# Unused matmuls in the first turns of a decoder layer, another order of the down products, and one low part on another engine

### Which function is being tuned?

```python
x = x + attention(layernorm(x))       # 16 heads of 128, 4 key/value heads, rotary, window of 128
x = x + cross(layernorm(x))           # fp8-rounded batch matmul with the context
x = x + experts(layernorm(x))         # 32 experts, top 4

def experts(x):
    rw, sel = top_k(softmax(x @ router_w.T), 4)
    for e in range(32):
        h = silu(x @ gate_w[e].T) * (x @ up_w[e].T)
        out += weight_of(e) * (h @ down_w[e].T)
```

### Which lines change?

It does three things. A new function issues matmuls whose result nobody reads, on weights already in place, into a bank that is not in use yet; it is called with 1, 4, 4, 2, 2 and 0 matmuls at six places ahead of work for which TensorE waits, two of them before the first turn and four in turns 0 to 2. A down product waits for h_hi alone, does its six matmuls with h_hi, then waits for h_lo and does the three with h_lo. And the low part of the fifth chunk's up weights is made by GpSimd, in the order of its other low parts, and no longer by VectorE.

```diff
+BRIDGE_KEY, BRIDGE_QUERY, BRIDGE_TURN, BRIDGE_PROBS, BRIDGE_ROWS, BRIDGE_SCORES = 1, 4, 4, 2, 2, 0
...
-    low_on_dve = {(c, DOWN) for c in range(TURN_CHUNKS, CHUNKS)} | {(4, UP)}
+    low_on_dve = {(c, DOWN) for c in range(TURN_CHUNKS, CHUNKS)}
...
+                def bridge(times):
+
+                    for _ in range(times):
+                        nc.tensor.matmul(acc_ps[:].rearrange("p a n -> p (a n)"), w_piece("wk", 0)[:, 0, 0:P], w_piece("wk", 0)[:, 0, :],
+                                         start=True, stop=True)
...
                 query(0, 1)
+                bridge(BRIDGE_KEY)
                 key(1)
+                bridge(BRIDGE_QUERY)
                 query(1, 0)
...
+                    if turn == 2:
+                        bridge(BRIDGE_ROWS)
                     if turn >= 2:
                         normed(turn + 2, 1)
+                    if turn == 1:
+                        bridge(BRIDGE_PROBS)
                     transposes(turn - 1, 0)
+                    if turn == 2:
+                        bridge(BRIDGE_SCORES)
                     if turn >= 1:
                         scores(turn, 2)
                     if turn >= 1:
                         scores(turn, 3)
+                    if turn == 0:
+                        bridge(BRIDGE_TURN)
                     key(turn + 2)
...
                 def down(c):
                     pe.wait_ge(chunk_low[c][DOWN], 1)
-                    pe.wait_ge(h_lo_done, c + 1)
+                    pe.wait_ge(h_hi_done, c + 1)
...
-                        last = mm3(acc[:, 0:C], (h_hi[:, c % 2, cols], h_lo[:, c % 2, cols]), (wh[:, i, :], wl[:, i, :]),
-                                   c == 0 and i == 0, c == CHUNKS - 1 and i == CB - 1)
+                        for n, w in enumerate((wh, wl)):
+                            nc.tensor.matmul(acc[:, 0:C], h_hi[:, c % 2, cols], w[:, i, :],
+                                             start=c == 0 and i == 0 and n == 0, stop=False)
+                    pe.wait_ge(h_lo_done, c + 1)
+                    for i in range(CB):
+                        cols = slice(i * P, (i + 1) * P)
+                        last = nc.tensor.matmul(acc[:, 0:C], h_lo[:, c % 2, cols], wh[:, i, :], start=False,
+                                                stop=c == CHUNKS - 1 and i == CB - 1)
...
-                    if (c + 2, UP) in low_on_dve:
-                        low_of_chunk(dve, nc.vector, c + 2, UP)
```

### Where does the old version spend its time?

How to read it: one execution, slowest core, us unless ns; L and a number is a source line. 1 busy time by engine, 2 the same in 40 slices (tenths; PEclk the granted TensorE clock), 3 DMA queues, 4 the chain that set the end, 5 groups by cost and what they waited for, 6 DMA issues and landing times.

```text
span 285.3 us, 5689 instructions; the slowest of 8 cores (282.8 to 285.3 us)
## 1 busy us (share of the span) xinstructions
PE 263.5 (92%) x1838; PEld 240.7 (84%) x1838; DVE 242.4 (85%) x651; ACT 216.4 (76%) x558; POOL 189.9 (67%) x158
## 2 busy tenths in 40 slices
PE   5769689799999999999979999999999989999996
PEld 2558478798998999899979998999999888789895
DVE  1559969999989999799999997989998776767973
ACT  1477689999999989697869896977978879067631
POOL 0048659956799895668778674769576759319930
PEclk9597979999999999999999999999999999999999
DMA  6895312000020000000008000000068000580000
GB/s 147 285 243 164 110 39 74 2 0 3 1 77 0 0 2 1 2 1 2 0 1 314 19 3 0 3 0 0 2 209 290 1 2 0 176 319 4 1 2 20
DMA packets 4781, 17.99 MB, mean 63 GB/s; under 512 B 912, under 2 KB 1808, under 8 KB 3600
## 3 DMA queue, kind: packets, MB, share of 16 engines
q1 hardware_dynamic: 4752, 17.63, 19.6%
HBM read 17.50 MB, written 0.13 MB: 62 GB/s over the span
## 4 chain that ended last, share of the span: by engine, by line
PE 66%; DVE 16%; ACT 9%; issue 5%; DMA 2%; POOL 0%; DVEq 0%; ACTq 0%; POOLq 0%
PE proj_ps L484 18%; PE acc_ps L484 10%; PE o_ps L484 10%; PE score_ps L484 6%; PE pt_ps L550 5%; PE score_ps L537 3%; PE gate_ps L687 3%; PE acc L484 3%; PE up_ps L484 3%; ACT probs L837 2%; DVE q_rot L1063 2%; PE gate_ps L484 2%; DMA x_res<-x_in 2%; DVE q_rot L1046 2%; DVE low_middle L420 2%
## 5 line engine op out<-in xcount | busy, mean ns | idle before, releaser
L837 ACT ACTIVATE probs<-probs,row_max 128x128 f32<-128x128 f32 (+1 forms) x128 | 57.2, 450 | 7.7 <-DVE row_max L1082 6.9
L1498 POOL TENSOR_TENSOR probs<-probs,row_inv 128x512 f32<-128x512 f32 (+1 forms) x32 | 47.9, 1499 | 9.0 <-DVE row_inv L1105 9.0
L484 PE MATMUL proj_ps<-xnt_hi,proj_hi 128*128 128x256 f32 x160 | 49.4, 309 | 4.3 <-DVE q_rot L1046 2.3
L1471 POOL TENSOR_TENSOR swap<-swap,sin_sb 128x512 f32<-128x512 f32 x32 | 46.1, 1442 | 10.0 <-ACT swap L797 9.9
L484 PE MATMUL proj_ps<-xnt_hi,proj_lo 128*128 128x256 f32 x160 | 46.9, 293 | 0.0
L484 PE MATMUL proj_ps<-xnt_lo,proj_hi 128*128 128x256 f32 x160 | 46.8, 293 | 0.0
L1063 DVE TENSOR_TENSOR q_rot<-q_rot,swap 128x512 f32<-128x512 f32 x32 | 40.2, 1255 | 0.1
L484 PEld LDWEIGHTS proj_ps<-xnt_hi,proj_hi 128*128 128x128 f32 x160 | 32.4, 203 | 6.0 <-DVE q_rot L1046 2.7
L484 PE MATMUL acc_ps<-out_hi,o_hi 128*128 128x256 f32 x120 | 33.8, 282 | 0.0
L1467 POOL TENSOR_TENSOR swap<-swap,sin_sb 128x256 f32<-128x256 f32 x16 | 13.1, 820 | 30.7 <-ACT swap L797 30.7
L484 PE MATMUL acc_ps<-out_lo,o_hi 128*128 128x256 f32 x120 | 33.6, 280 | 0.0
(11 more groups left out here) (250 smaller groups left out, 824.1 us busy)
## 6 DMA issues: line engine op xcount, KB each, us to landing
raw_middle<-expert_in SPq DMA_DIRECT2D x3, 1152.0 KB, 11.3
raw_end<-expert_in SPq DMA_DIRECT2D x3, 1152.0 KB, 11.6
raw_early<-expert_in SPq DMA_DIRECT2D x2, 1152.0 KB, 9.3
stage<-wq_in SPq DMA_DIRECT2D x4, 512.0 KB, 4.8
stage<-wo_in SPq DMA_DIRECT2D x4, 512.0 KB, 4.2
x_res<-x_in SPq DMA_DIRECT2D x4, 256.0 KB, 6.6
ctx_raw<-ctx_in SPq DMA_DIRECT2D x1, 1024.0 KB, 8.9
stage<-wk_in SPq DMA_DIRECT2D x1, 512.0 KB, 6.8
```

Source lines behind the costliest of these rows:

```text
L484: last = nc.tensor.matmul(dst, a, b_, start=start and n == 0, stop=stop and n == 2, skip_group_check=skip)
L837: last = nc.scalar.activation(p, p, ACT.Exp, bias=row_max[:, s % 2, h, blk:blk + 1], scale=-1.0, accum_out=row_sum[:, s % 2, h, blk:blk + 1])
L1471: nc.gpsimd.tensor_tensor(v, v, sin_sb[:].unsqueeze(1).to_broadcast([P, 2, T]), ALU.mult).then_inc(rope_sin, 1)
L1498: nc.gpsimd.tensor_tensor(p, p, inv, ALU.mult).then_inc(prob_norm, 1)
```

### How fast was the old version?

| what | value |
|---|---|
| time, median of 3 (lowest to highest) | 287.3 us (287.13 to 287.5) |
| profiled execution, its own time | 287.1 us |
| its span on the slowest core, core 1 (all cores) | 285.3 us (282.8 to 285.3) |
| busy on core 1: PE, DVE, ACT, POOL | 263.5, 242.4, 216.4, 189.9 us |
| mean granted TensorE clock, cores 0 to 7 | 0.982, 0.975, 0.975, 0.994, 1.000, 0.982, 0.975, 0.976 |
| granted clock of core 1, 7 to 14, 21 to 28, 35 to 42 us | 0.58, 0.76, 0.76 |
| granted clock of core 3 in the same stretches | 0.76, 1.00, 1.00 |
| DVE busy on core 1, 21 to 28 and 28 to 35 us | 7.00 and 7.00 of 7 us |
| PE waits on core 1, 14 to 56 us | q_rot (DVE) 4 times, 3.5 us; v_lo (DVE) once, 2.0 us; probs (POOL) once, 1.4 us |
| PE waits on core 1 from 255 us on | low_middle (DVE) once, 0.5 us |
| POOL's last six low parts of weights, core 1 | 259.55 to 273.30 us |
| PE matmuls of 512 columns at full clock, core 1, 28 us: start to start | 0.23 us |

### What was predicted before the run?

Bound by VectorE from about 21 to 34 us, then TensorE and ScalarE, in the chunk loop TensorE almost alone. Clock 0.6 x 0.9, chunk 0.8 and order 0.2 sum to 1.5 us; likeliest 285.6 us, range 284.8 to 286.7.

### Did it help?

Faster: a run takes 0.76% less time than it did.

The changed kernel takes 285.18 us (median of 6 runs, 284.55 to 285.96) against 287.22 us for the kernel before, run beside it: a ratio of 0.9924, 95% interval 0.9898 to 0.9951, or 2.2 us less (287.22 x 0.0076). The profiled execution took 284.87 us; its slowest core is core 2.

The account below looks back on a forecast made before the run.

Parts of the forecast that it names:

- The clock costs 0.94 us: Start, behind the wait for v_lo: one clock dip costs 0.94 us; four unused matmuls save about 0.9, six chances in ten.
- The earlier dips are worth little: Start, before 31 us: the clock's dips lie under VectorE's work and are worth little; no size given.
- The fifth chunk saves 0.8 us: Chunk loop: GpSimd makes the fifth chunk's low part some 4 us earlier than VectorE, ending a 0.47 us wait; saves 0.8 us.
- The order of the down products saves 0.2 us: End of the chunk loop: high parts first let the last down product start before h_lo, an estimated 0.2 us.
- The sum: Whole kernel: 0.6 x 0.9 + 0.8 + 0.2 = 1.5 us saved on average, 1.9 with the clock kept, 1.0 without.
- The strongest way to slower: Start: clock still falls and 13 matmuls delay real work, 3.0 us against 1.0 saved, giving 289.3 us; slower 0.07.

### Why was the prediction mostly right?

The changed kernel took 285.18 us against 287.22 (ratio 0.9924, 0.9898 to 0.9951); 285.6 us had been forecast, with a range of 284.8 to 286.7. The main cause of the gain is in two places: the experts' chunk loop became about 1.2 us shorter on every core (from the third norm's transposes to the result 31.2 us before, 30.0 after), and TensorE's clock no longer fell behind the one long wait of the pipeline's first turns, the wait for v_lo (the low part of the values, which VectorE makes) that ends at about 35 us, which is worth about 0.9 us (from the end of that wait to the scores at about 50 us it was 15.85 us on the slowest core before, and is 14.90 on the slowest core now).

- **The clock costs 0.94 us.** The prediction read this off by comparing a core whose granted clock fell from 35 us on (0.76) with one whose clock stayed at 1.00, over the stretch between two scores (at about 31 and 50 us) in the same execution before. That held: from the end of the wait for v_lo on, the six cores that lost the clock took 15.53 to 16.04 us, the two that kept it 14.90 and 14.92. With only the unused matmuls added, all eight cores kept 1.00 there and the kernel took 0.9960 of the time (0.9944 to 0.9977), 1.15 us less (0.7 to 1.6). With the four unused matmuls that stand ahead of the wait for v_lo left out of the change, three cores fell again and took 19.17 to 19.36 us between the scores, and five did not and took 18.18 to 18.22 us. The clock had been given six chances in ten to stay up; from 35 to 42 us it stayed up on all eight cores of the three kernels that have these four.
- **What the unused matmuls do.** They shorten no wait's end: the projection behind the wait for v_lo begins at 34.80 us, against 34.76 before. The four ahead of it shorten the idle time, from 1.99 to 1.09 us, and the matmuls behind it then run 0.12 us apart, at 2.4 GHz, where they ran 0.21 us apart, at 1.2 GHz. The Trainium skill, page "TensorE: Matmul & The Clock Gate", section "What's actually happening", puts it so: "the default state is throttled, and activity releases the throttle." The trace agrees as far as the row of the clock goes: the granted clock from 35 to 42 us is 0.76 behind 1.99 us of idle time on the slowest core before and 1.00 behind 1.09 us on the slowest core now. The idle time alone does not decide: two cores before kept 1.00 behind 2.00 and 2.01 us. What set them apart is not shown; that none of the 24 cores with the four in place fell there, and 20 of 24 in the three kernels with no unused matmul did, is.
- **The earlier dips are worth little.** The prediction said so since VectorE is busy all the time from 21 to 34 us. With only the four unused matmuls ahead of the wait for v_lo, beside the changes in the chunk loop, seven cores still had a clock of 0.76 to 0.89 from 21 to 28 us, and the kernel took 0.9935 of the time (0.9911 to 0.9959), not told apart from the whole change. The traces show no gain from the other nine where the four stand: from the end of that wait on both kernels take 14.88 to 14.92 us on every core, and from VectorE's first rotation of the queries (17.87 us on the slowest core of the change) to the end of the wait the kernel with the four alone takes 16.3 us on five cores and 16.9 on three, the whole change 16.9 on all eight. Without the four the other nine do something: five of eight cores kept the clock, where one of eight had kept it with no unused matmul at all (one execution each). The dip from 7 to 14 us lies ahead of VectorE's full stretch and of the first unused matmul; no run tests what it costs.
- **The fifth chunk saves 0.8 us.** Right: with only that low part moved to GpSimd the chunk took 3.46 us and not 4.27, and the loop 30.43 us and not 31.2. GpSimd was to finish its last part 2.3 us later, about 1 us before TensorE wants it; counted from the third norm's transposes it finished 1.8 us later (23.60 us against 21.81), 1.3 us before.
- **The order of the down products saves 0.2 us.** This is the step that missed: the term of the sum was 0.2 us and measured 0.46 us, since only the last down product's wait had been counted. The one before it waited too: it began 0.42 us behind the transposes ahead of it, with h_lo ready just before, and begins 0.24 us behind them now. With no chunk left to put between, each of the last two down products stands directly behind the making of its h_lo, and the high parts first cover both. The two errors of size, 0.26 us here and a clock that was weighed at six in ten and stayed, both point to the lower time.
- **The sum.** The measured terms, 0.94, 0.79 and 0.46 us, add to 2.2 us, which is the gain. The forecast of 285.6 us follows from neither of the prediction's own sums: 1.9 us saved gives 285.4 (287.3 - 1.9), 1.5 us gives 285.8. It lies between them, and its small distance from the result is no proof of the terms.
- **The strongest way to slower** was that thirteen unused matmuls stand ahead of real work, 3.0 us, while the clock still falls. Neither came: with the unused matmuls alone the kernel is faster. In the trace of the changed kernel they end before the wait that they stand in does.

What the start gains comes to the time with scatter. When the clock stays up, the start goes mostly by when x arrives: the first transposes of x come at 8.07 to 10.19 us on the eight cores of the changed kernel, and the slowest core is the one with the latest; in the run with the four matmuls alone it was a core with 11.02 us. In the profile before, the slowest core had x at 9.09 us and lost its clock, while two cores with x at 10.12 and 10.22 us kept it and ended 1.07 us earlier.

### What carries over to other kernels?

Where one core's clock falls and another's does not in the same execution, the difference between the two over a stretch that both run, begun at the end of a wait that both have, is the price of the low clock, and a few unused matmuls at the head of the one wait before that stretch can save it (here four, in a wait of 2.0 us); other waits may be left alone when another engine is busy all through them. A wait of one engine for a job that a second engine does late can be ended by giving that job to a third engine which comes to it earlier, if its last job still has time to spare. At the end of a loop, where nothing is left to put between, issue first the products whose operands come first, and count every iteration that drains the pipeline, not the last alone.

### What did the runs show of the hardware?

The same subtraction of 128x768 elements on VectorE, with two inputs in SBUF, took very different times in the kernel before, on core 1:

```profile
263.94 2.61 DVE L420 TENSOR_TENSOR low_middle<-raw_middle,high_rotated 128x768 fp32r<-128x768 f32 x1
...
267.84 1.22 DVE L420 TENSOR_TENSOR low_middle<-raw_middle,high_rotated 128x768 fp32r<-128x768 f32 x1
...
276.32 0.95 DVE L420 TENSOR_TENSOR low_end<-raw_end,high_late 128x768 fp32r<-128x768 f32 x1
```

The first, which TensorE waited for, and the second ran while GpSimd made low parts of its own (259.55 to 273.30 us); the third ran when GpSimd was done. So a part of the fifth chunk's wait was probably two engines in each other's way; no run set this apart. The Trainium skill, page "SBUF — State Buffer", section "Who interferes with whom", says that a VectorE instruction with two SBUF inputs contends with a GpSimd instruction that reads SBUF; the rows agree with it, with 0.95 us alone and 1.22 to 2.61 us beside GpSimd.
